# Delta-rule scan: T applied to the values less keys times state, and the long filter fed from values laid out by channel

**Profile.** The page is one execution under the profiler, slowest core; times in us unless marked ns, Lnnn a source line. Parts: engine busy times, 40 slices in busy tenths (PEclk is TensorE's granted clock), DMA queues, the critical chain, the costliest instruction groups (busy, mean ns, idle before and its releaser), DMA issues.

```text
span 377.8 us, 14574 instructions
## 1 busy us (share of the span) xinstructions
PE 316.3 (84%) x6339; PEld 234.4 (62%) x6339; DVE 242.4 (64%) x520; ACT 158.2 (42%) x295; POOL 141.9 (38%) x237
## 2 busy tenths in 40 slices
...
GB/s 231 216 19 28 16 31 3 5 76 56 90 40 59 44 62 86 59 42 36 80 97 127 26 30 83 111 78 23 56 55 112 34 113 49 57 57 49 29 29 28
DMA packets 59325, 23.83 MB, mean 63 GB/s; under 512 B 36864, under 2 KB 57088, under 8 KB 59136
## 3 DMA queue, kind: packets, MB, share of 16 engines
...
## 4 chain that ended last, share of the span: by engine, by line
PE 65%; ACT 11%; issue 10%; DVE 8%; DMA 3%; POOL 3%; DVEq 0%; ACTq 0%; POOLq 0%
PE psum L559 21%; PE psum L612 9%; PE psum L743 6%; PE psum L680 6%; PE psum L769 4%; PE psum L599 3%; PE psum L705 3%; PE psum L806 2%; PE psum L798 2%; PE psum L754 2%; POOL back L500 2%; PE psum L730 2%; PE psum L815 2%; ACT back L1051 1%; DMA back<-yg_d,slots 1%
## 5 line engine op out<-in xcount | busy, mean ns | idle before, releaser
L440 POOL TENSOR_TENSOR rn<-ss,mh 128x16 f32<-128x16 f32 x8 | 24.6, 3086 | 43.4 <-DVE ss L1257 42.2
L500 POOL DMA_INDIRECT back<-yg_d,slots x24 | 23.6, 982 | 35.9 <-issue 32.2
L488 POOL DMA_INDIRECT xg_d<-cen,slots x24 | 24.3, 1012 | 21.4 <-DVE slots L1435 12.9
L478 POOL TENSOR_TENSOR g<-gm,mh 128x16 f32<-128x16 f32 x4 | 11.7, 2925 | 51.2 <-DVE gm L1582 51.2
L559 PE MATMUL psum<-v_hc,toep_room 32*32 32x64 f32 x768 | 26.1, 283 | 4.4 <-issue 4.4
L559 PEld LDWEIGHTS psum<-v_hc,toep_room 32*32 32x32 f32 x768 | 21.1, 128 | 7.5 <-issue 7.5
L1471 DVE TENSOR_TENSOR v_room<-toep_room,psum 128x512 f32<-128x512 f32 (+1 forms) x24 | 15.7, 654 | 15.6 <-ACT toep_room L1024 11.8
L769 PE MATMUL psum<-w_sb,v_room 128*128 x180 | 25.4, 287 | 0.1
L559 PE MATMUL psum<-vb,t_t 32*32 32x32 f32 x512 | 15.9, 215 | 10.2 <-issue 7.5
L769 PEld LDWEIGHTS psum<-w_sb,v_room 128*128 128x128 f32 x180 | 23.0, 198 | 1.6 <-issue 1.0
L1024 ACT ACTIVATE toep_room<-psum 128x512 f32<-128x512 f32 (+1 forms) x24 | 13.7, 570 | 22.1 <-PE psum L743 21.8
...
## 6 DMA issues: line engine op xcount, KB each, us to landing
...
```

The costliest lines, as they stand in the source:

```text
L440: pool.tensor_tensor(rn[:, a, :], ss[:, a, :], mh[:, 0:M], ALU.pow).then_inc(s["rn_ready"], 1)
L488: pool.indirect_dma_start(xg_d[b % 2][:, :], to, cen2[:, j, :], None).then_inc(s["scattered"], 16)
L500: pool.indirect_dma_start(back[:, k, j, :], None, yg_d[c % 2][:, :], of).then_inc(s["gathered"], 16)
```

**Old kernel.**

| | before |
|---|---|
| median of 3 runs, us | 380.26 |
| profiled execution: time / span, us | 379.56 / 377.8 |
| TensorE matmul busy, us (share) | 316.3 (84%) |
| VectorE busy, us (share) | 242.4 (64%) |
| ScalarE busy, us (share) | 158.2 (42%) |
| GpSimd busy, us (share) | 141.9 (38%) |
| mean granted TensorE clock | 0.864 |

**Computes.**

```python
v = v * beta[..., None]
kb = k * beta[..., None]
...
T = A + jnp.eye(chunk, dtype=A.dtype)
u = T @ v
w = T @ kb
def step(S, inp):
    qi, ki, ui, wi = inp
    attn = jnp.where(tri_s, 0.0, qi @ jnp.swapaxes(ki, -1, -2))
    u_i = ui - wi @ S
    o = qi @ S + attn @ u_i
    S = S + jnp.swapaxes(ki, -1, -2) @ u_i
    return (S, o)
...
short = _fir_conv(v, fir_short_w)
longp = _fir_conv(v, fir_long_w)      # 63 taps, one filter for each channel
```

**Change tried.** The product w of T with the keys times beta, made ahead for the whole pair, is gone, with its copy to SBUF. In its place the keys times beta are transposed once (`key_turn`, VectorE), and every scan step but the first multiplies them with the state (`scan_ks`, TensorE), takes the product off the values in place (`state_off`, VectorE), and multiplies T with what is left (`scan_u`). GpSimd copies the values to `v_c`, ordered channel, chunk, sequence, and the long filter reads its 64 columns from there side by side. Some tiles share the room of `v_c` later. The order lists of all engines are written anew; below, of TensorE's list, only its first lines.

```diff
-        conv:1:0 conv:1:1 fir:0:0 fir:0:1 fir:0:2 fir:0:3 fir:0:4 fir:0:5 fir:0:6 fir:0:7 conv:1:2 conv:1:3 fir:0:8 fir:0:9
-        beta:1:0 fir:0:10 fir:0:11 attn:0:0 fir:0:12 fir:0:13 fir:0:14 t16:0:0 t16:0:1 t16:0:2 fir:0:15 fir:0:16 t16:0:3
-        fir:0:17 fir:0:18 t32:0:0 t32:0:1 t32:0:2 t32:0:3 fir:0:19 g:1:0 w:0:0 w:0:1 w:0:2 g:1:1 w:0:3 u:0:0 fir:0:20 s:0:0
-        fir:0:21 u:0:1 fir:0:22 s:0:1 fir:0:23 u:0:2 conv:2:0 s:0:2 fir:0:24 fir:0:25 u:0:3 fir:0:26 s:0:3 fir:0:27 u:0:4
...
+        conv:1:0 conv:1:1 fir:0:0 attn:0:0 fir:0:1 fir:0:2 fir:0:3 conv:1:2 conv:1:3 t16:0:0 t16:0:1 beta:1:0 t16:0:2
+        t16:0:3 fir:0:4 fir:0:5 fir:0:6 t32:0:0 t32:0:1 t32:0:2 t32:0:3 fir:0:7 fir:0:8 fir:0:9 u:0:0 fir:0:10 fir:0:11
+        s:0:0 fir:0:12 fir:0:13 ks:0:1 fir:0:14 fir:0:15 fir:0:16 u:0:1 g:1:0 s:0:1 fir:0:17 ks:0:2 g:1:1 u:0:2 fir:0:18
+        fir:0:19 s:0:2 fir:0:20 fir:0:21 ks:0:3 fir:0:22 fir:0:23 u:0:3 fir:0:24 fir:0:25 conv:2:0 s:0:3 fir:0:26 fir:0:27
...
+        v_c_room = sb("v_c_room", DH * (2 + NC) * B)
+        v_c = v_c_room[:, :].rearrange("p (c n b) -> p c n b", c=DH, b=B)
+        xg_flat, hm_flat, x2t = parts(v_c_room, 2 * CHUNK * D, 2 * TOK, TOK)
...
+                if p == 0 and k == 0:
+                    sp.wait_ge(s["fir_done"], len(FIR))
...
             power(0)
+            for i in range(NPAIR):
+                pool.wait_ge(s["v_ready"], i + 1)
+                pool.tensor_copy(v_c[:, :, :, 2 * i:2 * i + 2].rearrange("p c n b -> p b n c"),
+                                 v_hc[:, 2 * i:2 * i + 2, :, :]).then_inc(s["v_turned"], 1)
             pool.memset(back[:], 0.0).then_inc(s["zero_rows"], 1)
...
             def long_filter(c):
                 if c == 0:
-                    pe.wait_ge(s["v_ready"], NPAIR)
+                    pe.wait_ge(s["v_turned"], NPAIR)
                     pe.wait_ge(s["toep_loaded"], 16)
...
-                                lambda q: v_hc[q, :, 2 - lag:2 - lag + NC, c],
+                                lambda q: v_c[q, c, 2 - lag:2 - lag + NC, :],
...
-            def w(p, part):
-
-                held()
-                if part == 0:
-                    bank_of(TB, "w_ready", p + 1)
-                    pe.wait_ge(s["t32_ready"], p + 1)
-                    pe.wait_ge(s["kb_ready"], p + 1)
-                chunks(quarter(part), lambda m: ps[TB], 32, lambda q, m: kb[q, m, :],
-                       lambda q, m: t32_t[q, m, :]).then_inc(s["w_done"], 1)
...
+            def scan_ks(p, n):
+
+                held()
+                pe.wait_ge(s_ready[n - 1], p + 1)
+                if n == 1:
+                    pe.wait_ge(s["kbt_ready"], p + 1)
+                    freed(pe, "delta_ready", p)
+                for k in range(2):
+                    m = k * NC + n
+
+                    ins = heads(OUTPUTS, DH * m, DH, lambda q: kb_t[q, m, :], lambda q: s_sb[q, k, :],
+                                start=True, stop=True)
+                ins.then_inc(s["ks_done"], 1)
...
             def scan_u(p, n):
...
                 else:
-                    pe.wait_ge(s_ready[n - 1], p + 1)
-                if n == 1:
-                    pe.wait_ge(s["w_ready"], p + 1)
+                    pe.wait_ge(s["vb_left"], p * (NC - 1) + n)
                 for k in range(2):
                     m = k * NC + n
                     ins = heads(SCAN, U_COL[n] + DH * k, DH, lambda q: t32_t[q, m, :], lambda q: vb[q, m, :],
-                                start=(n in (0, NC - 1) and k == 0), stop=(n == 0))
-                    if n:
-                        ins = heads(SCAN, U_COL[n] + DH * k, DH, lambda q: wneg_t[q, m, :], lambda q: s_sb[q, k, :],
-                                    start=False, stop=True)
+                                start=(n in (0, NC - 1) and k == 0), stop=True)
                 ins.then_inc(s["u_done"], 1)
...
-            def w_out(p, _):
-                act.wait_ge(s["w_done"], p * 4 + 4)
-                act.activation(wneg_t[:, :, :], ps[TB][:, :].rearrange(bank, m=M), ACT.Copy,
-                               scale=-1.0).then_inc(s["w_ready"], 1)
...
+            def key_turn(p, _):
+
+                dve.wait_ge(s["kb_ready"], p + 1)
+                freed(dve, "u_done", p * NC)
+                dve.transpose(flat(kb_t[:, :, :]), flat(kb[:, :, :])).then_inc(s["kbt_ready"], 1)
+
+            def state_off(p, n):
+
+                dve.wait_ge(s["ks_done"], p * (NC - 1) + n)
+                if n == 1:
+                    dve.wait_ge(s["vb_ready"], p + 1)
+                vb_n = vb[:, :, :].rearrange("p (b n) d -> p b n d", b=2)[:, :, n, :]
+                ks = OUTPUTS.rearrange("p (b n d) -> p b n d", b=2, d=DH)[:, :, n, :]
+                dve.tensor_tensor(vb_n, vb_n, ks, ALU.subtract).then_inc(s["vb_left"], 1)
```

More of the change, by code:

```diff
@@ L64 @@
     "SP": """
-        blocks_out:1:0 blocks_in:1:0 blocks_out:2:0 blocks_in:2:0 xg:0:0 xg:0:1 xg:0:2 xg:0:3 blocks_out:3:0 ye:0:0
-        blocks_in:3:0 ye:0:1 xg:1:0 xg:1:1 ye:0:2 xg:1:2 xg:1:3 ye:0:3 ye:1:0 comb:0:0 xg:2:0 xg:2:1 ye:1:1 ye:1:2 xg:2:2
-        ye:1:3 xg:2:3 ye:2:0 comb:1:0 ye:2:1 ye:2:2 ye:2:3 comb:2:0""",
+        blocks_out:1:0 blocks_in:1:0 blocks_out:2:0 blocks_in:2:0 blocks_out:3:0 xg:0:0 xg:0:1 xg:0:2 xg:0:3 blocks_in:3:0
+        ye:0:0 ye:0:1 xg:1:0 xg:1:1 ye:0:2 xg:1:2 ye:0:3 xg:1:3 ye:1:0 comb:0:0 ye:1:1 ye:1:2 xg:2:0 xg:2:1 ye:1:3 xg:2:2
@@ L68 @@
+        xg:2:3 ye:2:0 comb:1:0 ye:2:1 ye:2:2 ye:2:3 comb:2:0""",
     "POOL": """
-        rn:1:0 off:1:0 inv:1:0 inv:1:1 inv:1:2 rn:2:0 mix_root:0:0 off:2:0 inv:2:0 ln_root:0:0 inv:2:1 inv:2:2 rn:3:0
-        scatter:0:0 mix_root:1:0 off:3:0 ln_root:1:0 inv:3:0 inv:3:1 inv:3:2 scatter:1:0 mix_root:2:0 ln_root:2:0 gather:0:0
+        rn:1:0 off:1:0 inv:1:0 inv:1:1 inv:1:2 rn:2:0 off:2:0 inv:2:0 mix_root:0:0 inv:2:1 inv:2:2 ln_root:0:0 rn:3:0
+        scatter:0:0 inv:3:0 inv:3:1 mix_root:1:0 inv:3:2 off:3:0 ln_root:1:0 scatter:1:0 mix_root:2:0 gather:0:0 ln_root:2:0
@@ new lines @@
+        t16:0:3 fir:0:4 fir:0:5 fir:0:6 t32:0:0 t32:0:1 t32:0:2 t32:0:3 fir:0:7 fir:0:8 fir:0:9 u:0:0 fir:0:10 fir:0:11
+        s:0:0 fir:0:12 fir:0:13 ks:0:1 fir:0:14 fir:0:15 fir:0:16 u:0:1 g:1:0 s:0:1 fir:0:17 ks:0:2 g:1:1 u:0:2 fir:0:18
+        fir:0:19 s:0:2 fir:0:20 fir:0:21 ks:0:3 fir:0:22 fir:0:23 u:0:3 fir:0:24 fir:0:25 conv:2:0 s:0:3 fir:0:26 fir:0:27
+        ks:0:4 conv:2:1 u:0:4 fir:0:28 fir:0:29 s:0:4 fir:0:30 conv:2:2 ks:0:5 fir:0:31 conv:2:3 u:0:5 beta:2:0 s:0:5 ks:0:6
+        u:0:6 s:0:6 ks:0:7 u:0:7 s:0:7 hx:0:0 t16:1:0 t16:1:1 t16:1:2 t16:1:3 hx:0:1 t32:1:0 t32:1:1 t32:1:2 t32:1:3 u:1:0
@@ new lines @@
+        s:1:0 hs:0:0 ks:1:1 hs:0:1 u:1:1 s:1:1 g:2:0 ks:1:2 logits:0:0 g:2:1 u:1:2 conv:3:0 s:1:2 conv:3:1 ks:1:3 u:1:3
+        conv:3:2 s:1:3 conv:3:3 ks:1:4 u:1:4 s:1:4 ks:1:5 beta:3:0 u:1:5 out:0:0 s:1:5 ks:1:6 u:1:6 s:1:6 ks:1:7 u:1:7 s:1:7
+        x2t:0:0 hx:1:0 router:0:0 hx:1:1 hs:1:0 hs:1:1 t16:2:0 t16:2:1 t16:2:2 t16:2:3 logits:1:0 g:3:0 pos:0:0 g:3:1
+        ids:0:0 t32:2:0 t32:2:1 t32:2:2 t32:2:3 u:2:0 s:2:0 ks:2:1 u:2:1 s:2:1 ks:2:2 u:2:2 s:2:2 x:0:0 ks:2:3 u:2:3 s:2:3
+        x:0:1 ks:2:4 gv:0:0 u:2:4 out:1:0 s:2:4 ft:0:0 ks:2:5 gv:0:1 u:2:5 x:0:2 dn:0:0 gv:0:2 s:2:5 x2t:1:0 ft:0:1 ks:2:6
@@ new lines @@
+        router:1:0 u:2:6 ft:0:2 s:2:6 gv:0:3 ks:2:7 x:0:3 u:2:7 t16:3:0 t16:3:1 t16:3:2 t16:3:3 dn:0:1 t32:3:0 t32:3:1
+        t32:3:2 t32:3:3 s:2:7 ft:0:3 gv:0:4 u:3:0 pos:1:0 s:3:0 gv:0:5 ks:3:1 hx:2:0 hs:2:0 hx:2:1 hs:2:1 u:3:1 ids:1:0
+        gv:0:6 s:3:1 logits:2:0 dn:0:2 ks:3:2 dn:0:3 u:3:2 ft:0:4 s:3:2 gv:0:7 ft:0:5 ks:3:3 dn:0:4 ft:0:6 dn:0:5 ft:0:7
+        dn:0:6 x:1:0 dn:0:7 u:3:3 s:3:3 x:1:1 ks:3:4 gv:1:0 u:3:4 gv:1:1 s:3:4 x:1:2 out:2:0 ks:3:5 gv:1:2 u:3:5 ft:1:0
+        s:3:5 ft:1:1 gv:1:3 ks:3:6 x:1:3 dn:1:0 u:3:6 dn:1:1 s:3:6 x2t:2:0 gv:1:4 ks:3:7 router:2:0 u:3:7 ft:1:2 s:3:7
@@ L92 @@
+        gv:1:5 ft:1:3 hx:3:0 hx:3:1 pos:2:0 gv:1:6 hs:3:0 hs:3:1 dn:1:2 logits:3:0 ids:2:0 dn:1:3 ft:1:4 gv:1:7 ft:1:5
+        dn:1:4 ft:1:6 dn:1:5 ft:1:7 dn:1:6 dn:1:7 x:2:0 gv:2:0 x:2:1 out:3:0 gv:2:1 ft:2:0 x:2:2 gv:2:2 dn:2:0 ft:2:1 gv:2:3
+        ft:2:2 dn:2:1 x2t:3:0 ft:2:3 gv:2:4 x:2:3 dn:2:2 dn:2:3 gv:2:5 ft:2:4 router:3:0 dn:2:4 ft:2:5 gv:2:6 dn:2:5 ft:2:6
+        gv:2:7 dn:2:6 ft:2:7 gate:3:0 gate:3:1 dn:2:7 gate:3:2 gate:3:3 value:3:0 value:3:1 value:3:2 value:3:3 gate:3:4
         value:3:4 value:3:5 gate:3:5 gate:3:6 y:3:0 gate:3:7 y:3:1 value:3:6 value:3:7 gate:3:8 gate:3:9 value:3:8 value:3:9
-        gate:3:10 gate:3:11 y:3:2 y:3:3 value:3:10 value:3:11 gate:3:12 gate:3:13 value:3:12 value:3:13 gate:3:14 gate:3:15
@@ L94 @@
-        y:3:4 y:3:5 value:3:14 value:3:15 y:3:6 y:3:7""",
+        gate:3:10 gate:3:11 y:3:2 y:3:3 value:3:10 value:3:11 gate:3:12 value:3:12 value:3:13 gate:3:13 gate:3:14 y:3:4
+        gate:3:15 y:3:5 value:3:14 value:3:15 y:3:6 y:3:7""",
     "ACT": """
-        temp:0:0 k_silu:1:0 fir:0:7 q_silu:1:0 square:0:0 tanh:1:0 qk_sq:1:0 fir:0:15 y_out:0:0 w_out:0:0 u:0:0 raw:0:0
```

(57 more changed lines are left out.)

17 lines of the change are left out of this document (9 added, 8 removed).

**Predicted.** TensorE was taken to bound the changed stretch; -11 (products) - 8 (filter) + 8 (scan latency) + 1.5 (copies) gave about -10 us, and with a few more from the new order 367 us, range 354 to 384.

**After the run.** Change in run time: +1.4%.

The changed kernel took 385.37 us (median of 26 runs, 379.55 to 389.32) against 380.08 us of the kernel before (26 runs). The ratio is 1.0144 with a 95% interval of 1.01 to 1.0189: 1.4% slower, about 5 us. 367 us had been forecast, with a range of 354 to 384. Ratios here are taken without disturbed runs and medians over all runs, so the two can differ by some tenths of a per cent, at most by one.

The account below looks back on a forecast made before the run.

Parts of the forecast that it names:

- 11 us of products leave TensorE: Products w leave TensorE: 512 records, 8.5 us busy plus 2.8 us of issue gaps, 11.3 us in all.
- the filter gets 8 us shorter: Long filter on TensorE: with the new layout its 768 records and 26.1 us take about two thirds, 8 us less.
- the scan gets 8 us of latency: Scan steps: a second round of matmuls and a VectorE subtraction add 31 us if all bare; 8 us counted.
- the copies cost 1 to 2 us: GpSimd's copies of the values hold up the start of the long filter by 1 to 2 us; 1.5 in the sum.
- the new order was to bring a few more: The rewritten order lists may bring a few us more, beyond the sum of about -10 us.
- the copies on GpSimd fall mostly where it is idle: GpSimd's copies of the values fall mostly in its idle time, costing only 1 to 2 us at the filter's start.
- TensorE's 84% of the span: TensorE, busy 84% of the span and working its list in order, was said to bound the stretch being changed.
- The step that took the 8 us from the stretch between 57 and 86 us: There the filter passes at 39 ns a record, same-shaped scores with side-by-side columns at 27; hence 8 us less for the filter.
- the 1.1 that had been worked out: Extra time of a bare scan step from two matmul rounds with a subtraction between: about 1.1 us, 28 times, 31 us.
- not a quarter: Share of the scan's 31 us expected to show, as pairs 0, 2 and 3 have work between steps: a quarter, 8 us.
- the 0.4 us counted for a handover: In a bare scan step, a handover to TensorE was taken to cost about 0.4 us.
- The strongest way to the other side: TensorE waits at most subtractions, two thirds of 31 us shows, filter gain lost: about 387 us; over 2% slower had 0.17.

**Why the prediction was wrong.**

About 10 us less was forecast, in four terms: 11 us of products leave TensorE, the filter gets 8 us shorter, the scan gets 8 us of latency, the copies cost 1 to 2 us; the new order was to bring a few more. The kernel became 5 us slower, 385.37 us against 380.08. Both halves of the change had the wrong sign: the layout was to bring 6.5 us and cost about 4, the new scan was to bring 3 and cost about 3.

**The main cause is the new layout of the values, forecast as -6.5 us and measured as +4.** Alone in the old kernel it made 382.73 us of 378.69 (ratio 1.0202, 1.0078 to 1.0326); taken out of the changed kernel it left 379.79 beside 378.69, 1.1 us over the kernel before, where the full change is 5.3 over (by the ratio, 1.0131 against 1.0144, this second run decides nothing; its trace ends 5.1 us before that of the changed kernel, of which 1.7 us lie ahead of the first copy). The step that failed is "the copies on GpSimd fall mostly where it is idle": GpSimd was idle, but VectorE was not, and no term of the sum stood for it. The delay of the filter's own start had been put right: TensorE waited 1.6 us for the last copy, and 2.0 us with the layout alone. Between 40 and 60 us of the kernel before VectorE was busy for 17.6 of 20 us, and the turned queries, which TensorE's next scores of pair 0 read, stand at the end of that work in VectorE's list. A copy of GpSimd holds up a VectorE operation with two inputs in SBUF until the copy ends: 0.2 us became 1.1 us and 0.75 became 1.5; four operations lost 2.8 us in sum. By the Trainium skill, "SBUF — State Buffer", section "Who interferes with whom", VectorE's second input comes through the read interface that it shares with GpSimd, whoever issues first has it for the whole instruction, and an operation with one input outside the two-port modes isn't touched. The trace agrees: a multiply-add went from 0.75 to 1.51 us and a transpose between stretched operations kept 0.71 us. With the same copies made by ScalarE the stretched operations were back at their old length, the queries were turned 2.8 us earlier, and the whole kernel took 382.59 us beside 378.88, a ratio of 1.0014 (0.9949 to 1.0078) where the change has 1.0144 (1.01 to 1.0189). By the medians 1.6 of the 5.3 us are gone, by the ratio all of them. That VectorE's delay is the way in which the layout costs its time is the best account that the runs leave, but the link to the end isn't shown. With the layout alone the first copy of u was 3.1 us late in pair 0 and on time in pair 1 (126.14 and 126.10 us), and 3.2 us were missing again at the end; with ScalarE's copies the lead of 2.8 us was gone at 58 us, where the granted clock was lower (0.68 against 0.88 from 50 to 60 us), and the span was 3.0 us shorter all the same.

The kernel before could have warned. Its first multiply-add of the short filter took 1.33 us, where later ones of the same line and shape took 0.71 us, and it started at 28.54 us, while GpSimd worked on two tiles in SBUF (from 28.05 us, 1.27 us long).

**The gain of the layout was real, and was lost where it fell.** That the filter would lose a quarter to a third of its 26.1 us was about right: 19.2 us. At full clock 192 records took 2.88 us in place of 5.46, though they ended only 0.3 us earlier, as they had waited for the last copy. But with the layout alone the scores behind the filter, which wait for VectorE, started at 57.52 us in place of 54.93: what was left of the filter's gain became a wait. The prediction took TensorE's 84% of the span for the limit of this stretch. The step that took the 8 us from the stretch between 57 and 86 us, where the old filter passed at 39 ns and the scores at 27 ns a record, failed as well: with the layout alone and the clock still at 0.59 (60 to 80 us), 268 records took 10.0 us from 60 to 89 us, 37 ns a record. Why the layout brings so little there, no run shows.

**The scan was mis-sized on both sides.** The removed products were to give 11.3 us and the longer steps to take 8. With the new scan alone in the old order the kernel took 381.9 us beside 378.88, 3.0 us slower. TensorE's busy time fell by only 5.1 us (where the rest of the 8.5 us of w went was not isolated), and the four scans became 12.9 us longer from first to last step. A bare step costs 0.70 us more, less than the 1.1 that had been worked out, but the share that shows is 0.46 us a step, two thirds of it, and not a quarter: between s and u of the old order there is mostly one other step, in some places none, and now two handovers must be covered. The 1.1 us had come out too long because the 0.4 us counted for a handover is TensorE's whole idle time, in which ScalarE's copy of 0.22 us runs too; from the end of that copy to the matmul it was 0.14 us (139.27 to 139.41 us). TensorE waited 22 times for ScalarE's state, 10.6 us, against 4 times and 1.9 us before.

**The new order may have brought about 2 us, together with the new scan; that isn't shown.** Scan and layout alone cost 3.0 and 4.0 us, 7.0 as a sum, and the whole change costs 5.3; without the layout the new scan and the new order are 1.1 us over the kernel before, with the old order 3.0. The old scan put back into the new order, with the layout, is worst, 389.2 us. These last differences are of the size of the spread between runs, so the 2 us are an estimate, and by the ratios the new scan without the layout stands at 1.0131 in the new order and at 1.0135 in the old, which is no gain. The strongest way to the other side had been named as the waits for the subtractions, with the filter's gain lost because its matmuls only filled waits. The second half came true. For the first, two thirds of the longer step did show in the old order; but with the subtraction and its wait left out of the changed kernel it still took 384.48 us, so in the new order those waits weren't what turned the result. The lead of 3 to 4 us that this run had at the second output projection was down to 0.5 us at the third; which wait took it was not isolated.
